# Expert network of a language-model block: expert weights as stationary operand, intermediate features in the partitions, and the values' high halves in one copy

## Chip, cores and metric

The kernel runs on one NeuronCore of a Trainium2 chip. The metric is the device time of one execution in microseconds (us), lower is better. The runs shown are of the same program on the same inputs.

## What is computed

One decoder block on 2 x 1024 tokens of width 256. The rows of an embedding table are gathered; layer norm, causal attention with 16 heads of 64 (rotary positions) and a residual add follow; then layer norm and a mixture of experts: 8 experts with 704 intermediate features, two per token.

```python
def _moe(hidden_states, router_w, gate_w, up_w, down_w):
    ...
    logits = x @ router_w.T
    probs = jax.nn.softmax(logits.astype(jnp.float32), axis=-1)
    top_w, top_idx = jax.lax.top_k(probs, TOP_K)
    ...
    g = jnp.einsum('th,eih->tei', x, gate_w)
    u = jnp.einsum('th,eih->tei', x, up_w)
    h = jax.nn.silu(g) * u
    y = jnp.einsum('tei,ehi,te->th', h, down_w, w_te)
    return y.reshape(B, S, Hd)
h = _L0_tok_ref(x, L0_tok_W)
h = h + _L0_attn_ref(_layernorm(h, axis=-1), L0_attn_wqkv, L0_attn_wo)
h = h + _L0_ffn_ref(_layernorm(h, axis=-1), L0_ffn_router_w, L0_ffn_gate_w, L0_ffn_up_w, L0_ffn_down_w)
```

## The kernel before

Everything is written by hand, one instruction stream for each engine, with semaphores between them (`wait_ge`, `then_inc`). Nothing reorders the work: each engine runs its instructions as written. To keep the accuracy of float32, an operand is split into two float16 halves, high (the rounded value) and low (the rest), and a product is three matmuls: high x high, high x low, low x high. In the code these are the pairs `(a, d)` = (0, 0), (0, 1), (1, 0), where `a` is the half of the activations and `d` that of the weights.

**Attention** (`attention`, line 174) works in 16 units, each of a sequence and a pair of heads, of 24 slots each. In a slot TensorE makes one piece of scores, ScalarE two exponentials of it (L425, L426), GpSimd the low half of the probabilities (L375). Projections, row maxima, weighted values and the output of other units are placed between by tables of slots relative to a unit (`QK_AT`, `MAX_AT`, `V_AT`, `VALUES_AT`, ...). The values of a unit are projected in slot -5 (`project_values`, L530) into one of two PSUM pairs of banks. ScalarE copies them to float16 in two halves of 512 columns, in slots -4 and -3 (`value_high`, L417), each behind the exponentials of its slot, and VectorE makes the low half in slot -2 (`value_low`, L695). The next use but one of the pairs, a piece of the row maxima (`max_piece`, L544), waits for it. DMAs and splitting of the expert weights (`part_high`, `part_low`) go on beside this.

**The experts** (`experts`, line 791): after router, ranks and a token table, tokens lie sorted by expert in 39 tiles of 128 slots (`NJ`), and the expert of a tile is known only at run time: it stands in `tile_expert`, and TensorE's sequencer loads it into a register (`value_load`, L1105 and L1125, a TENSOR_LOAD). All expert weights lie in SBUF as halves (`w`). The addresses of the weights of this expert are worked out by the sequencer in register instructions (FUSED_REGOPS in the profile, `ISA` in the listings of the order). For each tile j TensorE does, in this order:

- `hidden_transpose(j - 1)`, L1121: 6 float32 transposes of the hidden rows, behind a wait for them (`hh_ready`)
- `x_transpose(j + 1)`, L1101: 4 transposes of the gathered rows of x
- `gate_up(j)`, L1113: x is stationary, 128 tokens; the weights move, 352 columns at a time, two halves of the features in two banks. 24 matmuls; tokens come out in the partitions
- `down_proj(j - 1)`, L1132: 18 matmuls of 256 columns with the transposed hidden halves `hT` stationary. 5 full chunks of 128 features and one of 64 that is padded to 128

```python
for j in range(1, NJ):
    hidden_transpose(j - 1)
    if j + 1 < NJ:
        x_transpose(j + 1)
    gate_up(j)
    down_proj(j - 1)
```

ScalarE does silu from PSUM (L1003), the high half of the transposed hidden rows (L1010) and the copy of the transposed x (L997). VectorE does the product with up (L1251), the low half (L1258) and the scaling of the output (`y_scale`, L1265). GpSimd gathers the x rows of tile j + 4 (L956) and adds the scaled output rows to `out` in DRAM (`add`, L966), each add behind the landing of the one before. Between the first tile's gate and up and the loop stand 64 small matmuls that place the gates (`slot_gates`, L1092).

Of the kernel before, what the change touches and what calls it, by code (L numbers as in the profile page):

```python
# [8 lines left out]
ALU = mybir.AluOpType  # L9
# [8 lines left out]
P = 128  # L18
# [17 lines left out]
UP_COL, DOWN_COL = KC * FF, 2 * KC * FF  # L36
# [36 lines left out]
V_AT, VHIGH_AT, VLOW_AT = -5, (-4, -3), -2  # L73
# [100 lines left out]
def attention(nc, sbt, sem, h, ident, norm, ids, emb, wqkv, wo, rope_c, rope_s, wexp, wsplit):  # L174
    stats, mv, veps, std, rstd = norm
    ctx = ExitStack()
    with ctx:
# [213 lines left out]
        def _(act):  # L391
# [62 lines left out]
            for g in range(FIRST_SLOT, END_SLOT):  # L454
# [181 lines left out]
        def _(dve):  # L636
# [55 lines left out]
            def value_low(n):  # L692
                dve.wait_ge(vhi_ready, 2 * n + 2)
# [97 lines left out]
def experts(nc, sbt, sem, h, ident, norm, banks, router, wsplit, xtab, out):  # L791
    stats, mv, veps, std, rstd = norm
    ctx = ExitStack()
    with ctx:
# [3 lines left out]
        def sm(name):  # L798
            return sem(ctx, name)
# [55 lines left out]
        y_at = FF + FC * P  # L855
        ht_at = y_at + 2 * DM
        free_at = ht_at + FC * P
        sg = work[:, 0:FF]
        hh = work[:, FF:y_at]
        y_sb = work[:, y_at:ht_at].rearrange("p (b d) -> p b d", b=2)  # L860
        hT = work[:, ht_at:free_at].bitcast(F16).rearrange("p (a c) -> p a c", a=2)
        col_token = work[:, y_at:y_at + TOPK * NT * SLOT_TILES // 2].bitcast(F16).rearrange(
            "p (k t j) -> p k t j", k=TOPK, t=NT)
        col_end = y_at + TOPK * NT * SLOT_TILES // 2
        col_hot = work[:, col_end:col_end + TOPK * NT * SLOT_TILES // 2].bitcast(F16).rearrange(
            "p (k t j) -> p k t j", k=TOPK, t=NT)
        row_hot = xhl[:, NT // 2:NT].rearrange("p (k i) a d -> p k (i a d)", k=TOPK).rearrange("p k (t r) -> p k t r", t=NT)
        col_gate = work[:, free_at:free_at + TOPK * NT * SLOT_TILES].bitcast(F16).rearrange(
            "p (a k t j) -> p a k t j", a=2, k=TOPK, t=NT)
# [17 lines left out]
        g_ready, u_ready, sg_ready, hh_ready = sm("g_ready"), sm("u_ready"), sm("sg_ready"), sm("hh_ready")  # L887
        ht_tp, ht_hi, ht_lo, y_ready, y_scaled = sm("ht_tp"), sm("ht_hi"), sm("ht_lo"), sm("y_ready3"), sm("y_scaled")
# [3 lines left out]
        ht_ps = banks[2:4]  # L892
        g_ps = banks[4:6]
        u_ps = banks[6:8]
# [4 lines left out]
        ht_cols = [(0, 4 * P), (4 * P, FC * P)]  # L899
# [82 lines left out]
        def _(act):  # L982
# [17 lines left out]
            def silu(j):  # L1000
                act.wait_ge(g_ready, j + 1)
                for c in range(2):
                    last = nc.scalar.activation(sg[:, c * FH:(c + 1) * FH], g_ps[c][:, 0:FH], ACT.Silu,  # L1003
                                                scale=1.0 / W_SCALE)
                last.then_inc(sg_ready, 1)

            def hidden_high(j):
                act.wait_ge(ht_tp, j + 1)
                for c, (lo, hi) in enumerate(ht_cols):
                    nc.scalar.activation(hT[:, 0, lo:hi], ht_ps[c][:, 0:hi - lo], ACT.Copy).then_inc(ht_hi, 1)  # L1010
# [17 lines left out]
            silu(0)  # L1028
            for j in range(1, NJ):
                hidden_high(j - 1)  # L1030
                if j + 1 < NJ:
                    x_copy(j + 1)
                silu(j)
            hidden_high(NJ - 1)

        @block.tensor
        def _(pe):
# [66 lines left out]
            def gate_up(j):  # L1104
# [3 lines left out]
                for at, ps, ready in ((0, g_ps, g_ready), (UP_COL, u_ps, u_ready)):  # L1108
                    for kc in range(KC):
# [218 lines left out]
```

## Time and profile before

| | us |
|---|---|
| runs | 1071.85, 1071.66, 1066.69 |
| median | 1071.66 |
| profiled execution, whole | 1066.57 |
| its span, first to last instruction | 1064.8 |
| attention in it | to about 750 |
| router, ranks, table | about 750 to 797 |
| expert tiles | 797 to 1054 |

In that execution TensorE is busy for 852.9 us (80%), VectorE 665.7 (63%), GpSimd 599.1 (56%), ScalarE 535.7 (50%). "PE" is TensorE's array, "PEld" its weight loads, "PEldq" a row of its sequencer, "DVE" VectorE, "ACT" ScalarE, "POOL" GpSimd. L numbers are lines of the kernel before. The duration of a matmul's row includes its latency, and matmuls overlap: for a train of them the start times count.

### The profile page before, as it was taken

The page shows a single profiled execution, that of the slowest core. Times are in us where ns is not written, and L with a number is a line of the kernel's source. Part 1 is how long each engine was busy: PE and PEld are TensorE (multiplying, and loading weights), DVE is VectorE, ACT ScalarE, POOL GpSimd, SP SyncE. Part 2 cuts the span into 40 slices and gives each one's busy share as a digit, 9 for nine tenths or more (in the row PEclk, how much of TensorE's full clock was granted, in tenths as well). Part 3 has the DMA queues.
Part 4 walks back from the last instruction along what each step waited for, and adds up shares of the span by engine and source line. Part 5 has one row for each costly group of instructions (what it writes and reads, how often), then busy time and mean ns, then how long its engine had stood idle before and what let it go on. Part 6 is the DMA issues. An engine that isn't in the chain of part 4 may idle for free. (4 is left out here: it accounts for less than half of the span.)

```text
span 1064.8 us, 23861 instructions
## 1 busy us (share of the span) xinstructions
PE 852.9 (80%) x9133; PEld 608.3 (57%) x9133; DVE 665.7 (63%) x1011; ACT 535.7 (50%) x1183; POOL 599.1 (56%) x568
## 2 busy tenths in 40 slices
PE   1367696888888888888888888887419999999995
PEld 1133464556565665665665655664317777777773
DVE  5556585877779679679679679555763333333332
ACT  2115555657566666566566666667512333333331
POOL 6115565668578678678687687667022444333331
PEclk9678796999999999999999999899559999999998
DMA  4324333354434444344444344322696222222221
GB/s 148 99 81 130 112 92 108 98 140 121 128 113 133 114 122 134 113 124 133 111 125 134 101 136 124 104 71 89 242 401 242 41 41 45 46 42 41 41 36 20
DMA packets 82924, 119.08 MB, mean 112 GB/s; under 512 B 7840, under 2 KB 66336, under 8 KB 81664
## 3 DMA queue, kind: packets, MB, share of 16 engines
q1 hardware_dynamic: 74560, 105.22, 31.9%
q0 software_dynamic: 8256, 12.33, 6.4%
q8 instruction: 78, 1.28, 0.5%
q14 instruction: 30, 0.25, 0.1%
HBM read 73.29 MB, written 44.17 MB: 110 GB/s over the span
## 5 line engine op out<-in xcount | busy, mean ns | idle before, releaser
L375 POOL TENSOR_TENSOR probs<-p,probs 128x512 f16<-128x512 f32 (+3 forms) x384 | 387.5, 1026 | 199.6 <-ACT probs L426 193.9
L425 ACT ACTIVATE p<-st 128x512 f32<-128x512 f32 (+3 forms) x384 | 193.0, 503 | 205.7 <-PE st L569 124.4
L707 DVE TENSOR_REDUCE mx<-pair 128x2 f32<-128x1024 f32 (+1 forms) x192 | 181.3, 953 | 94.3 <-PE pair L547 90.5
L426 ACT ACTIVATE probs<-st 128x512 f16<-128x512 f32 (+3 forms) x384 | 194.4, 508 | 0.0
L564 PE MATMUL st<-stack 128*128 128x512 f16 (+3 forms) x384 | 130.8, 341 | 48.0 <-ACT probs L426 47.5
L544 PE MATMUL pair<-stack 128*128 128x512 f16 (+3 forms) x384 | 108.4, 346 | 55.1 <-DVE v L695 19.5
L1113 PE MATMUL bank<-w_experts,x_halves 128*128 x936 | 148.3, 316 | 0.7 <-ACT x_halves L997 0.7
L966 POOL DMA_INDIRECT out<-work,slot_token x39 | 61.6, 1579 | 154.6 <-DVE work L1265 154.6
L584 PEld LDWEIGHTS ctx<-v,probs 128*128 128x128 f16 x3456 | 127.5, 100 | 24.1 <-issue 6.3
L584 PE MATMUL ctx<-v,probs 128*128 128x65 f16 x3456 | 137.4, 197 | 3.9 <-DVE v L695 2.0
L566 PE MATMUL st<-aug 65*128 65x512 f16 (+3 forms) x384 | 130.5, 340 | 0.0
L1113 PEld LDWEIGHTS bank<-w_experts,x_halves 128*128 128x128 f16 x936 | 90.8, 99 | 46.3 <-issue 1.1
L1010 ACT ACTIVATE work<-bank 128x512 f16<-128x512 f32 x78 | 34.0, 488 | 140.2 <-PE bank L1121 140.2
L518 PE MATMUL pair<-xT,w 128*128 128x512 f16 x384 | 91.6, 390 | 8.9 <-DVE mx L707 6.8
L1251 DVE SCALAR_TENSOR_TENSOR work<-bank,work 128x352 f32<-128x352 f32 x78 | 37.3, 520 | 96.1 <-PE bank L1113 96.1
L544 PEld LDWEIGHTS pair<-stack 128*128 128x128 f16 x384 | 35.6, 101 | 90.3 <-DVE v L695 22.3
L1132 PE MATMUL bank<-w_experts,work 128*128 x702 | 83.0, 273 | 1.8 <-DVE work L1258 1.8
L701 DVE SCALAR_TENSOR_TENSOR part<-part 128x544 f16<-128x544 f32 x64 | 74.4, 1163 | 13.8 <-ACT part L434 12.9
L564 PEld LDWEIGHTS st<-stack 128*128 128x128 f16 x384 | 38.5, 100 | 76.0 <-ACT probs L426 69.1
L1132 PEld LDWEIGHTS bank<-w_experts,work 128*128 128x128 f16 x702 | 68.6, 98 | 13.1 <-issue 2.1
L380 POOL TENSOR_TENSOR rope_a<-rope_a,rope_b 128x512 f32<-128x512 f32 x32 | 53.5, 1673 | 37.3 <-DVE rope_b L685 37.3
L518 PEld LDWEIGHTS pair<-xT,w 128*128 128x128 f16 x384 | 36.4, 100 | 57.3 <-DVE mx L707 13.5
(148 smaller groups left out, 1296.0 us busy)
## 6 DMA issues: line engine op xcount, KB each, us to landing
part<-wexp SPq DMA_DIRECT2D x64, 272.0 KB, 3.3
w_split<-part SPq DMA_DIRECT2D x64, 272.0 KB, 2.6
w_experts<-w_split SPq DMA_DIRECT2D x8, 2176.0 KB, 19.2
qk_rows<-high SPq DMA_DIRECT2D x32, 256.0 KB, 2.4
qk_rows<-low SPq DMA_DIRECT2D x32, 256.0 KB, 2.5
stack<-qk_rows SPq DMA_DIRECT2D x32, 256.0 KB, 3.6
stack<-qk_rows SPq DMA_DIRECT2D x64, 128.0 KB, 3.5
aug<-qk_rows SPq DMA_DIRECT2D x32, 256.0 KB, 4.4
```

What stands on the lines that cost most here:

```text
L375: nc.gpsimd.tensor_tensor(p16[1][:, s // NPC, c:c + w], p32[:, s % RING, 0:w], p16[0][:, s // NPC, c:c + w], ALU.subtract).then_inc(plo_do ...
L425: nc.scalar.activation(p32[:, s % RING, 0:w], st_ps[s % 2][:, 0:w], ACT.Exp)
L426: nc.scalar.activation(p16[0][:, s // NPC, c:c + w], st_ps[s % 2][:, 0:w], ACT.Exp).then_inc(st_free, 1)
L518: mm = nc.tensor.matmul(ps[:, f, :], w16[:, d, kc, u, P * f:P * (f + 1)], xT[:, a, kc, tok:tok + 512], start=(kc == 0 and a == 0 and d == ...
L544: mm = nc.tensor.matmul(ps[:, hh, 0:w], stack[:, n % 3, 2 + hh, qt * P:(qt + 1) * P], stack[:, n % 3, hh, 512 * hf:512 * hf + w], start=Tr ...
L564: nc.tensor.matmul(ps[:, 0:w], stack[:, n % 3, hh, kt * P:(kt + 1) * P], stack[:, n % 3, 2 + hh, q:q + w], start=True, stop=False)
L566: mm = nc.tensor.matmul(ps[:, 0:w], aug[0:65, n % 2, 2 + hh, kt * P:(kt + 1) * P], aug[0:65, n % 2, hh, q:q + w], start=False, stop=(q != ...
L584: mm = nc.tensor.matmul(acc, p16[a][:, hh, c:c + P], v[:, d, n % 2, kt, hh, :], start=(kt == 0 and a == 0 and d == 0), stop=(kt == qt and ...
L701: nc.vector.scalar_tensor_tensor(part16[:, 1, :], part32[:], W_SCALE, part16[:, 0, :], ALU.mult, ALU.subtract).then_inc(part_low_ready, 1)
L707: nc.vector.reduce_max(mx[:, :, hf].rearrange("p (h q) -> p h q", h=2)[:, :, qt], pair_ps[PAIR["max", n, i] % 2][:, :, 0:w], AX.X).then_in ...
L1113: mm = nc.tensor.matmul(ps[c][:, 0:FH], xT[:, j % 2, a * KC + kc, :], w[:, bass.ds(e, 1), d, lo:lo + FH].rearrange("p o f -> p (o f)"), st ...
L1132: mm = nc.tensor.matmul(y_ps[:, 0:DM], hT[:, a, c * P:(c + 1) * P], w[:, bass.ds(e, 1), d, lo:lo + DM].rearrange("p o d -> p (o d)"), star ...
```

## The change

**Experts.** The operands of gate and up change places. The weights are stationary, in chunks of 128 features, and the transposed x moves, 128 tokens. The features come out in the partitions, which is what the down projection needs, so `hidden_transpose` and its PSUM banks are gone. The 704 features are 5 full chunks (`FULL`) and 64 more (`REST`) of gate and of up; the two rests share one chunk, so there are 11 chunks: the weights are laid out anew on the host, in the same number of bytes. The chunks go to three banks for a tile, twice (`gu_ps`), and `gate_up` has a wait more, on `hh_ready`. ScalarE and VectorE work on a tile in a wide part (4 chunks) and a rest of smaller ones, and take the high half from SBUF instead of PSUM. In the down projection the low half of the last 64 features lies in the free half of the last chunk's partitions, with the weights there twice: 17 matmuls in place of 18. `hT` has two buffers. The order of the streams changes with it: VectorE scales the output of tile j - 1 behind the hidden halves of tile j.

**Attention.** The two copies of the values' high half become one of 1024 columns in slot -4, and the low half moves to slot -3.

```diff
-UP_COL, DOWN_COL = KC * FF, 2 * KC * FF
+
+FULL = FF // P
+REST = FF - FULL * P
+GU = 2 * FF
+DOWN_COL = KC * GU
...
-V_AT, VHIGH_AT, VLOW_AT = -5, (-4, -3), -2
+V_AT, VHIGH_AT, VLOW_AT = -5, -4, -3
...
-            def value_high(n, f):
+            def value_high(n):
                 act.wait_ge(v_ready, n + 1)
-                source = pair_ps[PAIR["v", n, 0] % 2][:, f, :].rearrange("p (t h d) -> p t h d", t=4, h=2)
-                nc.scalar.activation(v[:, 0, n % 2, 4 * f:4 * f + 4, :, 0:D], source, ACT.Copy).then_inc(vhi_ready, 1)
+                source = pair_ps[PAIR["v", n, 0] % 2][:, :, :].rearrange("p f (t h d) -> p (f t) h d", t=4, h=2)
+                nc.scalar.activation(v[:, 0, n % 2, :, :, 0:D], source, ACT.Copy).then_inc(vhi_ready, 1)
...
-                for f in range(2):
-                    if unit_at(g, VHIGH_AT[f]) is not None:
-                        value_high(unit_at(g, VHIGH_AT[f]), f)
+                if unit_at(g, VHIGH_AT) is not None:
+                    value_high(unit_at(g, VHIGH_AT))
...
+        hT = work[:, ht_at:half_at + FC * P].bitcast(F16).rearrange("p (b a c) -> p b a c", b=2, a=2)
...
+        gu_ps = [banks[2 + 3 * b:5 + 3 * b] for b in range(2)]
...
+            def silu_first(j):
+                act.wait_ge(gu_ready, 3 * j + 1)
+                if j > 0:
+                    act.wait_ge(hh_ready, 2 * j)
+                nc.scalar.activation(sg[:, 0:4 * P], gu_ps[j % 2][0][:, :], ACT.Silu,
+                                     scale=1.0 / W_SCALE).then_inc(sg_ready, 1)
+
+            def silu_rest(j):
+                act.wait_ge(gu_ready, 3 * j + 3)
+                rest = gu_ps[j % 2][2]
+                nc.scalar.activation(sg[:, 4 * P:5 * P], rest[:, 0:P], ACT.Silu, scale=1.0 / W_SCALE)
+                nc.scalar.activation(sg[0:REST, 5 * P:6 * P], rest[REST:P, 2 * P:3 * P], ACT.Silu,
+                                     scale=1.0 / W_SCALE).then_inc(sg_ready, 1)
+
+            def hidden_high(j, i):
+                lo, hi = ((0, 4 * P), (4 * P, 6 * P))[i]
+                act.wait_ge(hh_ready, 2 * j + i + 1)
+                if j >= 2 and i == 0:
+                    act.wait_ge(y_ready, j - 1)
+                nc.scalar.activation(hT[:, j % 2, 0, lo:hi], hh[:, lo:hi], ACT.Copy).then_inc(ht_hi, 1)
...
+            for j in range(NJ):
+                silu_first(j)
+                silu_rest(j)
+                hidden_high(j, 0)
+                hidden_high(j, 1)
+                if j + 2 < NJ:
+                    x_copy(j + 2)
...
-                for at, ps, ready in ((0, g_ps, g_ready), (UP_COL, u_ps, u_ready)):
-                    for kc in range(KC):
-                        for a, d in ((0, 0), (0, 1), (1, 0)):
-                            for c in range(2):
-                                lo = at + kc * FF + c * FH
-                                mm = nc.tensor.matmul(ps[c][:, 0:FH], xT[:, j % 2, a * KC + kc, :],
-                                                      w[:, bass.ds(e, 1), d, lo:lo + FH].rearrange("p o f -> p (o f)"),
+                if j >= 2:
+                    pe.wait_ge(hh_ready, 2 * (j - 1))
+                chunks = (tuple(range(4)), tuple(range(FULL, FULL + 4)), (4, FULL + 4, 2 * FULL))
+                for bank, group in zip(gu_ps[j % 2], chunks):
+                    for i, c in enumerate(group):
+                        for kc in range(KC):
+                            for a, d in ((0, 0), (0, 1), (1, 0)):
+                                lo = kc * GU + c * P
+                                mm = nc.tensor.matmul(bank[:, i * P:(i + 1) * P],
+                                                      w[:, bass.ds(e, 1), d, lo:lo + P].rearrange("p o f -> p (o f)"),
+                                                      xT[:, j % 2, a * KC + kc, :],
                                                       start=(kc == 0 and a == 0 and d == 0), stop=(kc == KC - 1 and a == 1))
-                    mm.then_inc(ready, 1)
-
-            def hidden_transpose(j):
-                pe.wait_ge(hh_ready, j + 1)
-                for c in range(FC):
-                    mm = nc.tensor.transpose(ht_ps[c // 4][:, (c % 4) * P:(c % 4 + 1) * P], hh[:, c * P:(c + 1) * P], ident[:])
-                mm.then_inc(ht_tp, 1)
+                    mm.then_inc(gu_ready, 1)
...
+                for c in range(FULL):
                     lo = DOWN_COL + c * DM
                     for a, d in ((0, 0), (0, 1), (1, 0)):
-                        mm = nc.tensor.matmul(y_ps[:, 0:DM], hT[:, a, c * P:(c + 1) * P],
-                                              w[:, bass.ds(e, 1), d, lo:lo + DM].rearrange("p o d -> p (o d)"),
-                                              start=(c == 0 and a == 0 and d == 0), stop=(c == FC - 1 and a == 1))
-                mm.then_inc(y_ready, 1)
+                        nc.tensor.matmul(y_ps[:, 0:DM], hT[:, j % 2, a, c * P:(c + 1) * P],
+                                         w[:, bass.ds(e, 1), d, lo:lo + DM].rearrange("p o d -> p (o d)"),
+                                         start=(c == 0 and a == 0 and d == 0), stop=False)
+
+                lo = DOWN_COL + FULL * DM
+                nc.tensor.matmul(y_ps[:, 0:DM], hT[0:REST, j % 2, 0, FULL * P:FC * P],
+                                 w[0:REST, bass.ds(e, 1), 1, lo:lo + DM].rearrange("p o d -> p (o d)"), start=False, stop=False)
+                nc.tensor.matmul(y_ps[:, 0:DM], hT[:, j % 2, 0, FULL * P:FC * P],
+                                 w[:, bass.ds(e, 1), 0, lo:lo + DM].rearrange("p o d -> p (o d)"),
+                                 start=False, stop=True).then_inc(y_ready, 1)
...
             for j in range(1, NJ):
-                hidden_transpose(j - 1)
                 if j + 1 < NJ:
                     x_transpose(j + 1)
                 gate_up(j)
                 down_proj(j - 1)
-            hidden_transpose(NJ - 1)
             down_proj(NJ - 1)
...
+            def gated(j, i):
+                dve.wait_ge(sg_ready, 2 * j + i + 1)
+                ps = gu_ps[j % 2]
+                if i == 0:
+                    dve.wait_ge(gu_ready, 3 * j + 2)
+                    if j > 0:
+                        dve.wait_ge(ht_lo, 2 * j)
+                    last = nc.vector.scalar_tensor_tensor(hh[:, 0:4 * P], ps[1][:, :], 1.0 / W_SCALE, sg[:, 0:4 * P],
+                                                          ALU.mult, ALU.mult)
+                else:
+                    nc.vector.scalar_tensor_tensor(hh[:, 4 * P:5 * P], ps[2][:, P:2 * P], 1.0 / W_SCALE,
+                                                   sg[:, 4 * P:5 * P], ALU.mult, ALU.mult)
+                    last = nc.vector.scalar_tensor_tensor(hh[0:REST, 5 * P:6 * P], ps[2][0:REST, 2 * P:3 * P], 1.0 / W_SCALE,
+                                                          sg[0:REST, 5 * P:6 * P], ALU.mult, ALU.mult)
                 last.then_inc(hh_ready, 1)
...
+            def hidden_low(j, i):
+                dve.wait_ge(ht_hi, 2 * j + i + 1)
+                if i == 0:
+                    last = nc.vector.tensor_tensor(hT[:, j % 2, 1, 0:4 * P], hh[:, 0:4 * P], hT[:, j % 2, 0, 0:4 * P],
+                                                   ALU.subtract)
+                else:
+                    nc.vector.tensor_tensor(hT[:, j % 2, 1, 4 * P:5 * P], hh[:, 4 * P:5 * P], hT[:, j % 2, 0, 4 * P:5 * P],
+                                            ALU.subtract)
+                    last = nc.vector.tensor_tensor(hT[REST:P, j % 2, 0, 5 * P:6 * P], hh[0:REST, 5 * P:6 * P],
+                                                   hT[0:REST, j % 2, 0, 5 * P:6 * P], ALU.subtract)
                 last.then_inc(ht_lo, 1)
...
-            for j in range(1, NJ):
-                hidden_low(j - 1)
-                gated(j)
-                y_scale(j - 1)
-            hidden_low(NJ - 1)
+            for j in range(NJ):
+                gated(j, 0)
+                gated(j, 1)
+                hidden_low(j, 0)
+                hidden_low(j, 1)
+                if j > 0:
+                    y_scale(j - 1)
```

How TensorE's stream stands in the tiles. First before, from the last transposes of x ahead of a later tile's gate and up; `ISA` rows are register instructions, `bank` is PSUM, `w_experts` the weights, `x_halves` the transposed x.

```order
L1101 MATMUL bank<-ident16b,xT_rows 128x128 x3
L1105 TENSOR_LOAD tile_expert
L1105 ISA x2
L1106 REGISTER_ALU
L1113 ISA [waits x_ready,w_ready]
L1113 MATMUL bank<-w_experts,x_halves 128x352
L1113 ISA
L1113 MATMUL bank<-w_experts,x_halves 128x352
L1113 ISA
L1113 MATMUL bank<-w_experts,x_halves 128x352
L1113 ISA
L1113 MATMUL bank<-w_experts,x_halves 128x352 x3
```

Four register instructions stand with six matmuls, and this comes four times a tile: 16 with 24. The same place in the changed kernel:

```order
L1109 MATMUL bank<-ident16b,xT_rows 128x128 [waits x_ready,x_loaded3]
L1109 MATMUL bank<-ident16b,xT_rows 128x128 x3
L1113 TENSOR_LOAD tile_expert
L1113 ISA x2
L1114 REGISTER_ALU
L1124 ISA [waits hh_ready,x_ready,w_ready]
L1124 MATMUL bank<-x_halves,w_experts 128x128
L1124 ISA
L1124 MATMUL bank<-x_halves,w_experts 128x128 x2
```

The last four rows come 22 times a tile (the waits only in the first): 44 register instructions with 66 matmuls. The down projection before, whose pattern the change leaves as it is (12 register instructions a tile in both):

```order
L1125 TENSOR_LOAD tile_expert
L1125 ISA x2
L1132 ISA [waits y_scaled,ht_lo]
L1132 MATMUL bank<-w_experts,work 128x256
L1132 ISA
L1132 MATMUL bank<-w_experts,work 128x256 x2
```

The pair of register instructions with one matmul and then two is the pattern that gate and up take on.

ScalarE's stream in attention, around the values (`v`), before:

```order
L426 ACTIVATE probs<-st 128x512
L417 ACTIVATE v<-pair 128x8x64
L425 ACTIVATE p<-st 128x384
L426 ACTIVATE probs<-st 128x384
L417 ACTIVATE v<-pair 128x8x64
L425 ACTIVATE p<-st 128x256
```

and in the changed kernel:

```order
L430 ACTIVATE probs<-st 128x512
L421 ACTIVATE v<-pair 128x16x64
L429 ACTIVATE p<-st 128x384
L430 ACTIVATE probs<-st 128x384
L429 ACTIVATE p<-st 128x256
```

The second copy's share now stands ahead of the exponentials of the slot of 384 columns.

## Rows read from the trace of the kernel before

**Rows 1.** Stretches: length, busy PE PEld DVE ACT POOL (instructions), PE clock, DMA share, GB/s
```profile
811.00:1047.00 236.00, 236.00 (x1910) 183.03 (x1908) 90.24 (x184) 80.27 (x184) 92.26 (x71) 1.00 0.26 44
420.00:431.00 11.00, 8.03 (x128) 6.07 (x125) 6.92 (x10) 8.78 (x20) 10.73 (x10) 1.00 0.41 118
431.00:437.00 6.00, 5.06 (x52) 3.65 (x53) 2.96 (x5) 2.01 (x6) 2.17 (x4) 0.72 0.55 144
```

**Rows 2.** Chain of waits, expert stage: start us, us, what
```profile
797.25 5.98 PE bank L1113 x24
...
902.16 3.58 PE bank L1113 x24
905.74 1.97 PE bank L1132 x18
907.71 0.66 PE bank L1121 x6
908.36 0.22 PE bank L1101 x4
```

**Rows 3.** Source lines, tile at 901 us: count: ns min/median/max, first to last start
```profile
L1113 PEldq FUSED_REGOPS  x16: 46/46/46, 901.4 to 903.4; - x16
...
L1125 PEldq TENSOR_LOAD <-tile_expert x1: 298/298/298, 903.5 to 903.5; - x1
...
L1132 PEldq FUSED_REGOPS  x12: 46/46/60, 904.3 to 905.7; - x12
...
L1105 PEldq TENSOR_LOAD <-tile_expert x1: 298/298/298, 907.0 to 907.0; - x1
...
L1113 PEldq FUSED_REGOPS  x16: 46/46/46, 907.8 to 909.9; - x16
```

**Rows 4.** Source lines, register instructions of two other tiles
```profile
L1113 PEldq FUSED_REGOPS  x16: 46/46/46, 927.2 to 929.0; - x16
...
L1132 PEldq FUSED_REGOPS  x12: 46/46/60, 929.9 to 931.5; - x12
...
L1113 PEldq FUSED_REGOPS  x16: 46/46/46, 1004.2 to 1006.2; - x16
...
L1132 PEldq FUSED_REGOPS  x12: 46/46/60, 1007.0 to 1008.5; - x12
```

**Rows 5.** Source line L1132, the last down projection
```profile
L1132 PEldq FUSED_REGOPS  x12: 46/46/60, 1051.2 to 1052.6; - x12
```

**Rows 6.** Timeline, the projection of the values: start us, us, instructions
```profile
424.33 2.84 PE L530 MATMUL pair<-w,xT 128*128 128x128 f16 x48
```

**Rows 7.** Timeline, the gate sums
```profile
803.07 1.78 PE L1092 MATMUL bank<-work,x_halves 128*128 128x39 f16 x64
```

**Rows 8.** Groups by form, 811 to 1047 us: busy us, mean ns of one, idle before
```profile
L1113 PEld LDWEIGHTS bank<-w_experts,x_halves 128*128 128x128 f16 x888 | 85.4, 98 | 41.8
...
L1258 DVE TENSOR_TENSOR work<-bank,work 128x512 f16<-128x512 f32 x37 | 25.6, 692 | 29.5 <-ACT work L1010 29.5
```

**Rows 9.** Chain of waits, the end of the span
```profile
1046.83 1.98 PE bank L1132 x18
...
1049.60 3.80 DMA out<-work,slot_token
...
1054.24 1.55 POOL out L966
```

**Rows 10.** Values: timeline; then who waited for L695; then ACT line L412
```profile
428.67 0.61 ACT L417 ACTIVATE v<-pair 128x512 f16<-128x512 f32 x1
...
429.89 0.65 ACT L417 ACTIVATE v<-pair 128x512 f16<-128x512 f32 x1
...
430.57 1.23 DVE L695 TENSOR_TENSOR v<-pair,v 128x1024 f16<-128x1024 f32 x1 [2.22 <-ACT v L417]
...
  PE pair L544: 16.9, 12
...
L412 ACT ACTIVATE high<-rope_a x32: 1056/1057/1057, 34.0 to 663.2; 128x1024 f16<-128x1024 f32 x32
```

More of the change, by code:

```diff
@@ L886, in experts @@
         xt_tp, x_ready = sm("xt_tp"), sm("x_ready")
-        g_ready, u_ready, sg_ready, hh_ready = sm("g_ready"), sm("u_ready"), sm("sg_ready"), sm("hh_ready")
-        ht_tp, ht_hi, ht_lo, y_ready, y_scaled = sm("ht_tp"), sm("ht_hi"), sm("ht_lo"), sm("y_ready3"), sm("y_scaled")
+        gu_ready, sg_ready, hh_ready = sm("gu_ready"), sm("sg_ready"), sm("hh_ready")
+        ht_hi, ht_lo, y_ready, y_scaled = sm("ht_hi"), sm("ht_lo"), sm("y_ready3"), sm("y_scaled")
         xt_ps = banks[0][:, :].bitcast(F16)
         y_ps = banks[1]
-        ht_ps = banks[2:4]
-        g_ps = banks[4:6]
-        u_ps = banks[6:8]
+        gu_ps = [banks[2 + 3 * b:5 + 3 * b] for b in range(2)]
         xt_rows_ps = [banks[i][:, :].bitcast(F16) for i in range(2)]
@@ L1244, in _ @@
                 last.then_inc(gate_hots, 1)
-            nc.vector.memset(hh[:, FF:FC * P], 0.0).then_inc(pad_zero, 1)
-            def gated(j):
-                dve.wait_ge(sg_ready, j + 1)
-                dve.wait_ge(u_ready, j + 1)
-                for c in range(2):
-                    last = nc.vector.scalar_tensor_tensor(hh[:, c * FH:(c + 1) * FH], u_ps[c][:, 0:FH], 1.0 / W_SCALE,
-                                                          sg[:, c * FH:(c + 1) * FH], ALU.mult, ALU.mult)
-                last.then_inc(hh_ready, 1)
@@ L1255, in hidden_low @@
-            def hidden_low(j):
-                for c, (lo, hi) in enumerate(ht_cols):
-                    dve.wait_ge(ht_hi, 2 * j + c + 1)
-                    last = nc.vector.tensor_tensor(hT[:, 1, lo:hi], ht_ps[c][:, 0:hi - lo], hT[:, 0, lo:hi], ALU.subtract)
+            nc.vector.memset(hh[REST:P, FULL * P:FC * P], 0.0).then_inc(pad_zero, 1)
+            def gated(j, i):
[12 more added lines that the diff above has]
+                                                          sg[0:REST, 5 * P:6 * P], ALU.mult, ALU.mult)
+                last.then_inc(hh_ready, 1)
@@ L1266, in y_scale @@
                                         ALU.mult).then_inc(y_scaled, 1)
-            gated(0)
             dve.wait_ge(gates_ready, 1)
@@ L1302 @@
     wqkv = np.concatenate([*halves, w_v.reshape(P, NP_, KC, P)], 3)
-    def up_layout(w):
-        return np.asarray(w).transpose(0, 2, 1).reshape(E, KC, P, FF).transpose(0, 2, 1, 3).reshape(E, P, KC * FF)
-    down = np.pad(np.asarray(L0_ffn_down_w).transpose(0, 2, 1), ((0, 0), (0, FC * P - FF), (0, 0)))
-    down = down.reshape(E, FC, P, DM).transpose(0, 2, 1, 3).reshape(E, P, FC * DM)
+    gate, up = (np.asarray(w).transpose(0, 2, 1) for w in (L0_ffn_gate_w, L0_ffn_up_w))
+    gate_up = np.concatenate([gate[:, :, :FULL * P], up[:, :, :FULL * P], up[:, :, FULL * P:], gate[:, :, FULL * P:]], 2)
+    gate_up = gate_up.reshape(E, KC, P, GU).transpose(0, 2, 1, 3).reshape(E, P, KC * GU)
+    down = np.asarray(L0_ffn_down_w).transpose(0, 2, 1)
+    down = np.concatenate([down, down[:, FULL * P:]], 1).reshape(E, FC, P, DM).transpose(0, 2, 1, 3).reshape(E, P, FC * DM)
     arrays = {
@@ L1315 @@
         "router": np.asarray(L0_ffn_router_w).T.reshape(KC, P, E).transpose(1, 0, 2).reshape(P, KC * E),
-        "wexp": np.concatenate([up_layout(L0_ffn_gate_w), up_layout(L0_ffn_up_w), down], 2),
+        "wexp": np.concatenate([gate_up, down], 2),
         "rope_c": rope_c,
```

45 lines of the change are left out of this document (11 added, 34 removed).

## The prediction

> **What bounds the kernel now.** I read the chain of waits first, because it says which engine each stage hangs on. In the expert stage (811 to 1047 us) TensorE is busy for all 236 us at full clock [rows 1]. The chain never leaves it: one tile costs 3.58 us of gate and up matmuls, 1.97 of down projection, 0.66 of hidden transposes and 0.22 of transposes of x, together 6.43 us [rows 2], and 38 steps of this follow on the first tile. So what counts is TensorE's time per tile, and the diff seems to cut it. The second view I read is the rows of TensorE's sequencer (PEldq), which the busy share leaves out. The expert is known only at run time, so addresses in `w` come from a register, and each new one costs a register instruction (FUSED_REGOPS; `ISA` in the listing). Their own 46 ns is not their price; their spacing is. In one tile 16 of them start between 901.4 and 903.4, and 12 between 904.3 and 905.7 [rows 3]; two other tiles have 1.8 and 2.0 us for 16, 1.6 and 1.5 for 12 [rows 4]. Six stretches, 10.3 us for 78 intervals: **0.132 us for each register instruction with the one to three matmuls behind it**. Before, 24 matmuls are thus issued in 2.1 us and executed in 3.58, so nobody sees it. The sequencer's account of a tile: 28 x 0.132 = 3.7; from each load of the expert's number (TENSOR_LOAD) to the first register instruction 0.85 (907.0 to 907.8 [rows 3], taken at the upper end of its rounding) and 0.75 (903.5 to 904.3 [rows 3], its lower end). That makes 5.3; the other 1.1 lie between the last register instruction of down and the next TENSOR_LOAD (905.8 to 907.0 [rows 3]), where the program waits for the hidden rows ahead of their transposes. It has 1 us to spare.
>
> **The change on TensorE's array.** Gate and up go from 24 matmuls of 352 columns to 66 of 128. The nearest row of such a train with a new weight load for each is the projection of the values: 48 in 2.84 us [rows 6], less the last one's own latency 0.22, over 47 intervals: 55.8 ns. 66 x 0.0558 = 3.68, +0.10. Down goes from 18 to 17 matmuls of 256 columns: 17 x 1.97/18 = 1.86, -0.11. The hidden transposes go: -0.66. Sum 5.76 a tile, 0.66 less than now.
>
> The row of 55.8 ns speaks against a rule of the Trainium skill: its page "TensorE: Matmul & The Clock Gate", section "Back-to-back issue gap", gives about 81 ns for each matmul of N = 128 in a sustained stream of loads and matmuls. By that the 66 would take 5.35 us. The row decides for 55.8, and the rule stands with the third rival.
>
> **The change on the sequencer.** Every chunk and k half of gate and up has two new addresses for three matmuls, so 44 register instructions stand where 16 stood; down keeps 12. I price them at the same 0.132: down's pattern before (one matmul, then two) is exactly the new pattern of gate and up. That matmuls without a register instruction cost the sequencer little shows in the gate sums, 64 with 64 loads in 1.78 us [rows 7]. And that the sequencer does set the pace when the array is hungry is seen in the last down projection, where the array waited: its 12 register instructions still take 1.4 us [rows 5], 0.127 each. A tile then costs the sequencer 0.1 (the wait instruction ahead of the transposes of x, an estimate: no more than the 0.13 of a register instruction) + 0.85 + 0.1 (a new wait, on `hh_ready`, by the same) + 44 x 0.132 (5.81) + 0.75 + 12 x 0.132 (1.58) = **9.2 us**, against 5.76 on the array. The sequencer becomes the bound; the pause at the transposes goes, and the account has left it out already. 9.2 - 6.43 = 2.8; times 38: **+106 us**. The first tile (5.98 us for its gate and up now, part of it at the low clock [rows 2]) keeps its columns and gets the 44 too, 5.8: +0.6 allowed.
>
> **What could be late next.** ScalarE and VectorE do the work on the hidden features, and no instruction of theirs is wider than 512; with VectorE's 0.69 for that width [rows 8] as the bound for both, ScalarE's six take at most 4.1 us a tile and VectorE's seven 4.8. Both end under 9.2, and the hidden halves of a tile are wanted only after the gate and up of the next one. All costed at nothing; were the sequencer no bound, they would still lie under 5.76. The scattered adds of the output wait for each other: issue to next issue 4.64 us at the end (1049.60 to 1054.24 [rows 9]), also covered. At the tail this chain shows. Before, the last add is issued 7.4 us after the end of the last gate and up matmuls (1046.83 to 1054.24 [rows 9]). Now VectorE does the output scale of the tile before behind the last hidden halves: down of that tile ends 2.7 us after those matmuls (0.65 + 11 x 0.132 + the last matmuls), the scale and issue add 1.0, and the last add follows 4.64 later, at 8.4: +1.0.
>
> **The values' high half.** ScalarE copies it in two pieces with the exponentials of a slot between: 428.67 to 430.54 is 1.87 us, then VectorE takes 1.23, and TensorE, which needs the pair of banks, waits 1.41 in each of 12 units, 16.9 us in all [rows 10]. One copy of 1024 elements takes 1.06 from SBUF [rows 10]; I take 1.05, and 0.82 us less per unit. VectorE idles there now (2.22 us [rows 10]), so the low half moves ahead with it. The exponentials now wait for the whole copy, 0.45 later, but those of the following slot come earlier, and the next unit's first scores hang on TensorE, not on them. 13 units (the last one too) x 0.82 = **-10.7 us**. Bounds: 0 if something else is late (the exponentials), and 20 if the short gap also spares the clock, which falls to the low level behind it as it does in this unit (0.72 over 431 to 437 us [rows 1]).
>
> **Sum.** +106 + 0.6 + 1.0 - 10.7 = +97. The profiled execution took 1066.6 us, so it gives 1163. The shown runs have a median 5 us above the profiled one (two of three at 1071.7); I allow 4 of that: **1167 us**. Own range: at the fastest stretch (0.120) the tile costs 8.5, +80, and with -20 for attention 1128; at the slowest (0.145) 9.9, +133, and with nothing from attention and +5 for the runs 1206. All corners at once are unlikely: 1132 to 1205.
>
> **Rivals.**
> *Register work is hidden.* If the 0.132 is slack (the sequencer idling since its queue is fed well enough) and 46 ns is the true cost, 44 take 2.0 us and the array is the bound: 38 x -0.66 = -25, attention -11: 1031. For it: in all of the stage the sequencer was ahead, so it may have had no need to hurry. Against: the last down projection, with a hungry array, keeps 0.127 [rows 5]. It decides on this side as soon as a register instruction costs under 0.071 us: the array's 5.76 less the sequencer's other 1.8 (0.1 + 0.85 + 0.1 + 0.75), over 56. Chance 0.09, of which 0.01 for a cost so near that point that it ends in a draw.
> *Register-addressed loads cost more.* The address now sits in the weight load; no row shows one. Bound below: nothing, as with the matmuls. Bound above: each of the 66 costs what a register instruction does, 66 x 0.132 = 8.7 more: +330 on top, near 1500; a third of that gives 1275. Against: matmuls with a register address and no new register instruction cost nothing visible. I take nothing. Chance 0.04 for over 1205.
> *Loads are the bound.* If register work is hidden but the array waits for each load's 98 ns [rows 8], gate and up take 66 x 0.098 = 6.5, the tile 8.7: +87 - 11, so 1143, inside my range for another reason. Against: the 55.8 ns. Chance 0.03. By the Trainium skill's 81 ns of that page and section, an estimate: tile 7.4, some 1094; the trace's train does not agree with it.
> *The clock falls.* The array would be active for 5.5 of 9.2 us. At the low level 13,312 columns take 11.1 us a tile: +178 - 11, 1234. For it: the clock falls in attention behind a wait of 1.4 us [rows 1, 10]. Against: the new gaps are tens of ns, 1 us at most, and attention held full clock from 420 to 431 us with TensorE "busy" 8.0 of 11 [rows 1]. Chance 0.03.
>
> **Chances.** Sequencer-bound as forecast 0.81, of which some 0.03 falls outside 1132 to 1205; with the 0.03 of the loads the range holds 0.81. Faster by over 0.5% (5 us, about what a measurement here can tell from nothing) is the first rival: 0.08, with 0.01 for no difference. All else is slower: 0.91.
>
> **What would show it.** In the changed profile: tiles 9.2 us apart; register instructions of the new gate and up line 44 a tile, spaced 0.12 to 0.14, right through; TensorE's matmuls with gaps before every register instruction and the idle put down to issue; granted clock still full; ACT and DVE far from busy; TensorE's wait for the values' low half in attention near 0.6 instead of 1.4. I am wrong if the tiles stand at 5.8 us, if matmuls come evenly every 56 ns, or if the clock row shows the low level in the stage.

## The result and the profile after

The changed kernel takes 1156.95 us (median of four runs, 1155.45 to 1160.51) against 1070.51 before on the same chip (also four runs, 1066.69 to 1071.85): ratio 1.082, interval [1.078, 1.086]. The profiled execution took 1156.35 us with a span of 1154.4, that of before 1064.8: 89.6 us more.

The span is cut at two starts of gate and up's load of the expert number. Source lines of the kernel before, then of the change (count: ns min/median/max, first to last start):

```profile
L1105 PEldq TENSOR_LOAD <-tile_expert x39: 295/300/487, 796.0 to 1041.8; - x39
```
```profile
L1113 PEldq TENSOR_LOAD <-tile_expert x39: 296/300/490, 781.2 to 1128.9; - x39
```

Up to the first tile 14.8 us are gained (796.0 to 781.2). The 38 steps of the expert stage take 347.7 in place of 245.8: 101.9 us more, 9.15 a tile on average where 6.47 stood. (The first step holds no down projection in either kernel and is shorter; tile times of the experiments below are such averages over 38 where they are read from the loads, and single steady tiles where from a chain.) What follows the last load takes 25.5 instead of 23.0: +2.5. Together +89.6.

The chain of waits of the change, for one tile (start us, us, what; answers to [rows 2]):

```profile
900.38 2.26 PE bank L1124 x25
902.64 0.07 issue
902.71 3.69 PE bank L1124 x41
906.40 0.61 issue
907.01 1.84 PE bank L1138 x15
908.85 0.21 PE bank L1143
909.06 0.21 PE bank L1145
909.28 0.22 PE bank L1109 x4
909.50 0.10 issue
909.61 1.42 PE bank L1124 x15
```

From 900.38 to 909.61 is one tile, 9.23 us, and no other engine is in the chain. The 66 matmuls of gate and up take 6.0 us for the 8448 columns that took 3.58 [rows 2] when they came as 24 x 352. The source lines of the same tile show by what (answers to [rows 3]):

```profile
L1124 PEld LDWEIGHTS bank<-x_halves,w_experts x66: 95/96/99, 900.4 to 906.1; 128*128 x66
L1124 PE MATMUL bank<-x_halves,w_experts x66: 219/227/228, 900.4 to 906.2; 128*128 128x128 f16 x66
L1124 PEldq FUSED_REGOPS  x44: 46/46/46, 900.3 to 906.0; - x44
...
L1138 PEldq FUSED_REGOPS  x10: 46/46/60, 906.9 to 908.1; - x10
```

44 register instructions start between 900.3 and 906.0, 43 intervals of 0.133 us, and the last weight load starts 0.1 behind the last of them. The windows of the change, first the expert stage, then attention (length, busy PE PEld DVE ACT POOL, clock, DMA share, GB/s; answers to [rows 1]):

```profile
785.00:1128.00 343.00, 315.08 (x3316) 239.18 (x3315) 106.12 (x264) 101.13 (x227) 90.83 (x70) 1.00 0.21 45
...
200.00:690.00 490.00, 422.54 (x5274) 292.79 (x5272) 382.45 (x459) 319.13 (x727) 370.48 (x349) 0.98 0.43 124
```

TensorE reads 92% busy in the expert stage, since each matmul's 219 ns overlaps the next one's and spans most gaps. The clock is at full speed, and VectorE and ScalarE are busy for under a third.

In attention, the source lines of the values' halves in the change (answers to [rows 10]):

```profile
L421 ACT ACTIVATE v<-pair x16: 1027/1032/1033, 78.7 to 691.3; 128x1024 f16<-128x1024 f32 x16
...
  PE pair L547: 3.8, 12
```

and, of the kernel before over the whole span, who waited for the low halves, and its window of attention:

```profile
  PE pair L544: 19.5, 15
...
  PE ctx L584: 2.0, 1
...
200.00:690.00 490.00, 418.58 (x5127) 289.16 (x5126) 375.83 (x451) 313.31 (x719) 362.74 (x338) 0.96 0.42 123
```

TensorE's wait for the low halves fell from 19.5 us to 3.8 in all, and its granted clock rose from 0.96 to 0.98 over the same stretch.

### The profile page after: what moved, and what is told of

The parts are those of the page before. It is cut to its first block and busy times, and to the rows that moved or that the text cites. A ratio compares the mean times of both kernels' runs of the same rounds, so it can differ in the third digit from the quotient of the medians.

```text
span 1154.4 us, 27857 instructions
## 1 busy us (share of the span) xinstructions
PE 917.8 (80%) x10498; PEld 655.1 (57%) x10498; DVE 677.9 (59%) x1089; ACT 552.5 (48%) x1206; POOL 597.2 (52%) x568
## 5 line engine op out<-in xcount | busy, mean ns | idle before, releaser
L379 POOL TENSOR_TENSOR probs<-p,probs 128x512 f16<-128x512 f32 (+3 forms) x384 | 385.3, 1024 | 185.0 <-ACT probs L430 181.7
L1124 PE MATMUL bank<-x_halves,w_experts 128*128 128x128 f16 x2574 | 231.5, 225 | 5.3 <-issue 0.9
L1124 PEld LDWEIGHTS bank<-x_halves,w_experts 128*128 x2574 | 179.9, 97 | 56.9 <-issue 16.1
L547 PE MATMUL pair<-stack 128*128 128x512 f16 (+3 forms) x384 | 104.6, 336 | 40.4 <-DMA stack<-qk_rows 12.5
L587 PEld LDWEIGHTS ctx<-v,probs 128*128 128x128 f16 x3456 | 124.4, 99 | 21.5 <-issue 4.5
L587 PE MATMUL ctx<-v,probs 128*128 128x65 f16 x3456 | 134.4, 195 | 2.3 <-DVE v L698 0.7
L1263 DVE SCALAR_TENSOR_TENSOR work<-bank,work 128x512 f32<-128x512 f32 x39 | 27.0, 691 | 159.1 <-PE bank L1124 159.0
L1138 PE MATMUL bank<-w_experts,work 128*128 x585 | 71.7, 274 | 24.9 <-issue 24.1
L704 DVE SCALAR_TENSOR_TENSOR part<-part 128x544 f16<-128x544 f32 x64 | 72.0, 1124 | 21.1 <-ACT part L438 20.2
L1138 PEld LDWEIGHTS bank<-w_experts,work 128*128 128x128 f16 x585 | 53.1, 97 | 39.4 <-issue 32.3
L1009 ACT ACTIVATE work<-bank 128x128 f32<-128x128 f32 x39 | 10.8, 278 | 120.5 <-PE bank L1124 120.5
## 6 DMA issues: line engine op xcount, KB each, us to landing
w_experts<-w_split SPq DMA_DIRECT2D x8, 2176.0 KB, 19.5
```

The costliest lines, as they stand in the source:

```text
L379: nc.gpsimd.tensor_tensor(p16[1][:, s // NPC, c:c + w], p32[:, s % RING, 0:w], p16[0][:, s // NPC, c:c + w], ALU.subtract).then_inc(plo_do ...
L547: mm = nc.tensor.matmul(ps[:, hh, 0:w], stack[:, n % 3, 2 + hh, qt * P:(qt + 1) * P], stack[:, n % 3, hh, 512 * hf:512 * hf + w], start=Tr ...
L587: mm = nc.tensor.matmul(acc, p16[a][:, hh, c:c + P], v[:, d, n % 2, kt, hh, :], start=(kt == 0 and a == 0 and d == 0), stop=(kt == qt and ...
L704: nc.vector.scalar_tensor_tensor(part16[:, 1, :], part32[:], W_SCALE, part16[:, 0, :], ALU.mult, ALU.subtract).then_inc(part_low_ready, 1)
L1124: mm = nc.tensor.matmul(bank[:, i * P:(i + 1) * P], w[:, bass.ds(e, 1), d, lo:lo + P].rearrange("p o f -> p (o f)"), xT[:, j % 2, a * KC + ...
L1138: nc.tensor.matmul(y_ps[:, 0:DM], hT[:, j % 2, a, c * P:(c + 1) * P], w[:, bass.ds(e, 1), d, lo:lo + DM].rearrange("p o d -> p (o d)"), st ...
```

## The experiments

Theory: TensorE's sequencer, at 0.132 us for each address register, sets the tile. Its rivals are the loads of the array, the clock, the new orientation itself, and the TENSOR_LOADs. Five of the kernels below ran once and have one time, without an interval; the others have a ratio against the kernel before on the same chip.

**The addresses fixed.** In the changed kernel, gate and up and the down projection read expert 0, so the kernel leaves out the choice of the expert:

```diff
-w[:, bass.ds(e, 1), d, lo:lo + P].rearrange("p o f -> p (o f)"),
+w[:, 0, d, lo:lo + P],
```

> The changed kernel, with every weight of the expert stage at a fixed address (expert 0's for all tiles): the 46 register instructions of gate and up and the 12 of the down projection go, matmuls, tiles and waits stay. It leaves out the choice of the expert. Theory (the instruction queue of TensorE is the bound, 132 ns for each register instruction): a tile falls from 9.20 us to what the array needs, about 5.8, so 1156 - 38 x 3.4 = about 1027 us. If the loads of the array were the bound, or the clock, a tile stays at 9.2 or falls by a few tenths at most: 1140 to 1156. If half of the time is register work and half loads, 1090.

1041.92 us, beside 1073.59 for the kernel before. Its loads (source line) and chain of waits:

```profile
L1113 PEldq TENSOR_LOAD <-tile_expert x39: 296/302/496, 787.6 to 1015.8; - x39
```
```profile
904.75 3.69 PE bank L1124 x66
908.44 1.64 PE bank L1138 x15
910.08 0.21 PE bank L1143
910.29 0.22 PE bank L1145
910.50 0.22 PE bank L1109 x4
910.73 3.69 PE bank L1124 x66
```

A tile takes 6.00 us, not 9.15. The same 66 loads and matmuls run in 3.69, and no issue time stands in the chain: loads, clock and orientation are out as causes. The edit takes out the 44 register instructions of gate and up and the 12 of the down projection, and leaves the TENSOR_LOADs. The time is 15 us over the forecast: the tile took 5.98 by this chain (904.75 to 910.73) and not 5.8, 7 us over 38 tiles, and the first load came 6.4 us later than in the change's profile, behind work that the edit does not touch.

**Half of gate and up's addresses fixed** (`w[:, 0, 0, lo:lo + P] if d == 0 else` the old operand; the choice of the expert is left out for these halves):

> The changed kernel with the high halves of the gate and up weights alone at a fixed address (expert 0's): 22 of the 44 addresses of a tile's gate and up remain register work. It leaves out the choice of the expert for these halves. Theory: a dose response of 22 x 0.132 = 2.9 us for each tile, tile 6.3 us, 1156 - 38 x 2.9 = about 1046 us, a little over the array's 5.8. If the cost lay in the TENSOR_LOADs and the waits and not in the number of register instructions: 1150. If the loads of the array were the bound: no change.

1060.07 us; chain of waits:

```profile
901.38 3.94 PE bank L1124 x66
905.32 0.01 issue
905.32 1.82 PE bank L1139 x15
907.14 0.21 PE bank L1144
907.36 0.21 PE bank L1146
907.57 0.22 PE bank L1109 x4
907.79 3.23 PE bank L1124 x54
```

6.41 us a tile (901.38 to 907.79) against 9.23 with 22 more register instructions: 0.128 us each (0.122 by the averages of all steps, 6.46 and 9.15). The forecast tile was 6.3 (the loads of the expert number run from 789.7 to 1035.2). The time is 14 us over its forecast of 1046: 6 from the tile, and 8.5 since the first load came that much later than in the change's profile, in a stage that the edit does not touch. The queue still sets this tile, by a little: it is 0.43 us longer than the array's 5.98, of which 0.25 lie in gate and up (3.94 for 3.69) and 0.18 in the down projection (1.82 for 1.64).

**The kernel before with fixed addresses** (the same edit in its two lines):

> The kernel before with every weight of the expert stage at a fixed address (expert 0's). It leaves out the choice of the expert. Theory: its queue has 1.2 us to spare in a tile and the chain of hidden values and waits sets 6.42 us, so a tile gets 0 to 0.4 us shorter: 1055 to 1066 us. Rival (register work is part of every tile of the kernel before as well, because it stands ahead of a matmul that the array waits for): 28 x 0.132 = 3.7 us less is impossible under an array of 5.5 or so, but 0.9 us less would be seen: 1031 us.

1067.24 us beside 1073.59, but single runs of before spread over that much. Its span is 1064.6 against 1064.8 of the profile before, and its loads start from 796.0 to 1041.6, as before: 6.46 us a tile where 6.47 stood. Its 28 register instructions a tile cost nothing that can be seen; 0 to 0.4 us a tile was forecast.

**The kernel before with more register work.** The same 24 matmuls, with

```diff
+                nc.tensor.reg_mov(again, e)
...
+                                nc.tensor.reg_add(again, again, 1)
+                                nc.tensor.reg_sub(again, again, 1)
+                                e = nc.tensor.snap(again, min_val=0, max_val=E - 1)
```

the last three ahead of each matmul of gate and up.

> The kernel before, same matmuls and shapes, its expert number passed through register instructions ahead of each of the 24 moves of gate and up: about 24 addresses at 0.132 and 23 single register instructions at about 0.09, 5.3 us of queue in place of 2.1. Theory: the queue becomes the bound of this kernel too, 0.1 + 0.85 + 5.3 + 0.1 + 0.75 + 1.58 = 8.7 us a tile, 1066 + 38 x 2.3 = about 1153 us, from register work alone. Rival (the new orientation of the matmuls, 66 loads of 128 x 128 in a tile, made the changed kernel slow and register work is hidden): 1066 to 1075.

1253.26 us: the direction of the theory, and 100 us over its forecast. Its source lines show the missed price:

```profile
L1116 PEldq FUSED_REGOPS  x23: 149/149/155, 1001.5 to 1008.5; - x23
```

The added work was fused into a longer instruction, 149 ns busy and not 46, and with the single one behind it a pair takes 7.0/22 = 0.32 us, where I had put 0.225. 24 x 0.32 = 7.7 in place of the 2.1 of the 16 plain ones, on a queue of 5.48 (6.42 less its pause): 11.1 us, and 11.15 were measured (loads from 799.9 to 1223.6). That came after the fact, so a half dose was forecast with that price, the added work `if at == 0` alone:

> The kernel before with the added register work of before_more_regs in the 12 moves of gate alone; the matmuls are those of before. The price is known now from that run's trace: a pair of a fused instruction (149 ns busy) and a single one (32 ns) stands 0.320 us after the pair ahead of it. Queue of a tile: 6.42 less the 0.94 that it pauses now = 5.48, less the 16 plain ones (2.11), plus 12 x 0.320 (3.84) and 8 plain ones (1.06): 8.27 us a tile, 1066.6 + 38 x 1.85 = 1137 us. Rival (the large rise of before_more_regs came from a stall that comes with its chain of values and not from the length of the queue, so that it would not halve): 1200 or more, or under 1100.

1139.60 us, and the tile is 8.29 (its loads):

```profile
L1107 PEldq TENSOR_LOAD <-tile_expert x39: 296/299/491, 797.9 to 1113.0; - x39
```

1137 and 8.27 were expected. Without one changed matmul, register work alone turns the kernel before from array-bound to queue-bound, at the price read from the spacing in the run ahead. The added instructions are of a longer kind, so this bears out the queue as a bound and the way of pricing it; the 0.13 itself is borne out by the half dose in the change.

**One load of the expert number** for both projections (`e = expert_of.pop(j)` in the down projection):

> The changed kernel, with the down projection taking the expert's number from the register that gate and up loaded, so that one of the two TENSOR_LOADs of a tile goes with the 0.75 us up to its first address. Theory (every 0.1 us of the queue is 0.1 us of the tile): 9.20 - 0.75 + 0 = 8.45 us a tile, 1157 - 28 = about 1129 us, ratio 1.055 to before. Rival (the load is hidden beside the matmuls that still run): 1155 to 1157.

1134.74 us, ratio 1.061 [1.058, 1.065]: 22 us by the ratios, 24.2 by the spans. Loads from 782.7 to 1105.1 make 8.48 a tile, where 8.45 was forecast. Its chain of waits:

```profile
902.52 4.21 PE bank L1126 x48
906.74 0.01 issue
906.75 1.72 PE bank L1126 x18
908.47 1.77 PE bank L1140 x15
```

The 0.61 of issue between the two projections is gone. So the second load is a smaller part of the same queue; the medians give some 6 us less than forecast, the spans 4.

**The attention part alone**, on the kernel before:

```diff
-V_AT, VHIGH_AT, VLOW_AT = -5, (-4, -3), -2
+V_AT, VHIGH_AT, VLOW_AT = -5, -4, -3
```

with the single copy of the change.

> The kernel before with the attention part of the change alone: one 1032 ns copy of the values' high halves in place of two, and the low halves one slot earlier. Theory (the two parts of the change are apart, and the attention part gave 14.8 to 16.7 us up to the expert stage): 1070.5 - 16 = about 1055 us, ratio 0.985. Rival (part of the earlier start of the expert stage came from the other code's layout or queue around it, or is given back in the expert stage): 1060 to 1066. My own price ahead of the result was 10.7 us: 1060.

1055.46 us, ratio 0.987 [0.984, 0.990]: 13.8 us less by the ratio, 13.3 by the medians. And the expert part alone, the changed kernel with the values as before:

> The changed kernel with the values' high halves in two copies as before (and the low halves in the slot of before), the expert part of the change alone. Theory (the two parts add up: the queue of TensorE sets the expert stage whenever it begins): 1157 + 14 = about 1171 us, ratio 1.096. Rival (the parts share something, such as the expert weights' arrival that the expert stage waits for): 1157 to 1163.

1170.91 us, ratio 1.0965 [1.094, 1.099], against 1.082 with both: 15.6 us. The two parts add up.

Two more kernels ask what in the copy it was. First the single copy, with the low halves left in slot -2:

> The kernel before with the single copy of the values' high halves, but the low halves left in slot -2, where they stand before. It tells apart what the gain in attention comes from. Theory A (the wait of TensorE for the low halves fell from 1.41 us to 0.3 us in a unit because they are written a slot earlier): most of the gain is missing, 1066 to 1070 us. Theory B (the copy itself, two of about 0.63 us and their overheads made into one of 1.03 us on ScalarE, whose queue of exponentials TensorE waits for): most of the gain is there, 1056 to 1060 us.

1055.15 us, ratio 0.986 [0.983, 0.988]. Then both copies kept, one right behind the other, `VHIGH_AT = (-4, -4)`:

> The kernel before with its two copies of the values' high halves (0.61 and 0.65 us) one right behind the other in slot -4, and no exponential between them. It tells apart two readings of the 14 us: Theory A (TensorE waits for the end of the last copy, and the exponential between the two copies is what delayed it): the span of the copies falls from 1.87 to about 1.3 us, 0.57 of the 0.84 us that the single copy gives, so two thirds of 14 us, 1059 to 1062 us. Theory B (it is ScalarE's whole work that counts, 0.23 us less in a unit with one copy, and exponentials are late otherwise): nothing, 1066 to 1070 us.

1053.09 us, ratio 0.987 [0.985, 0.990], no less a gain than the single copy, and 6 us more than was forecast at best (1059). Timeline and who waited for the low halves in it:

```profile
423.18 1.10 ACT L417 ACTIVATE v<-pair 128x512 f16<-128x512 f32 x2
...
  PE pair L544: 4.0, 13
```

Two copies back to back span 1.10 us, where 1.3 was assumed, one 1.03, and the two with exponentials between them 1.87 [rows 10]. Neither the merging nor the earlier slot of VectorE counts, but that no exponential stands between the halves.

Where the gain lies can be read from equal work in two profiles: from the start of one projection of the values to the start of a later one, in the kernel before and in the one with the attention part alone (windows, then TensorE's waits in them, one for the low halves and one for ScalarE's exponentials):

```profile
219.00:702.00 483.00, 413.47 (x5077) 286.45 (x5076) 367.71 (x442) 308.37 (x710) 354.23 (x333) 0.96 0.42 122
PE pair L544 <- DVE v L695: 16.9, 12, 1.4
PE st L564 <- ACT probs L426: 33.2, 48, 1.2
```
```profile
219.50:687.10 467.60, 403.32 (x5078) 278.74 (x5076) 364.64 (x442) 306.52 (x698) 349.40 (x333) 0.98 0.43 126
PE pair L543 <- DVE v L694: 1.8, 12, 0.2
PE st L563 <- ACT probs L426: 41.7, 54, 1.6
```

The stretch is 15.4 us shorter. The same matmuls are busy for 10.2 us less, at a granted clock of 0.98 for 0.96, and TensorE is idle for 5.2 us less (69.5 to 64.3). The wait for the low halves shrank by 15.1, but that for the exponentials grew by 8.5. So by this reading two thirds of the gain are the clock's and one third is waiting saved. That the shorter wait is what raised the clock is likely, but no run shows it apart.

**A version that keeps the new orientation and sheds the register work.** One load of the number, and VectorE copies the high halves of gate and up two tiles ahead to a fixed place (in `h`, free by then), from which TensorE reads them without a register:

```diff
+                nc.vector.tensor_copy(w_at[:, j % 2, :], w[:, bass.ds(e, 1), 0, 0:KC * GU].rearrange("p o f -> p (o f)")
+                                      ).then_inc(w_copied, 1)
...
+                                                      w_at[:, j % 2, lo:lo + P] if d == 0 and j >= 2 else
                                                       w[:, bass.ds(e, 1), d, lo:lo + P].rearrange("p o f -> p (o f)"),
```

> The changed kernel with one TENSOR_LOAD a tile, and with VectorE copying the high halves of the tile's gate and up weights (128 x 2816) to a fixed place two tiles ahead, from the third tile on, so that 22 of 44 addresses need no register work; results stay. Theory: the queue of a tile is 9.20 - 0.75 - 2.9 = 5.55 us, under the array's 5.97 (the tile with all addresses fixed), and VectorE has 3 us of work a tile to which a copy of 1 to 3 us comes: a tile of 6.0 us if the copy stays beside it, 1157 - 38 x 3.2 = about 1036 us, which is faster than both kernels. Rival (the copy stands in VectorE's queue between the hidden values and the down projection's wait, or it shares a port): 6.4 to 7.5 us a tile, 1050 to 1092 us.

1040.39 us, where 1036 was forecast, ratio 0.974 [0.971, 0.976]: faster than both kernels, and than the attention part alone (0.987). Its window, one line of its chain of waits and the source line of the copy:

```profile
811.00:1000.00 189.00, 189.00 (x2762) 173.82 (x2760) 117.24 (x252) 84.44 (x191) 101.27 (x64) 1.00 0.28 46
...
906.05 3.69 PE bank L1129 x66
...
L1297 DVE COPY h<-w_experts x37: 893/894/896, 792.6 to 1008.3; 128x2816 f16 x37
```

TensorE is busy throughout, the train of 66 is back at 3.69 us, and the loads from 780.6 to 1011.9 make 6.09 a tile. The copy costs VectorE 0.89 us a tile and delays nobody: VectorE is busy for 117 of 189 us, and TensorE has no idle time in them.

## Why the prediction held, and where it did not

**The bound moves to the sequencer: held.** Tiles 9.15 us apart on average, 9.23 in the tile shown, 9.2 forecast. The fixed addresses, the half dose in the change and the two doses in the kernel before show it from both sides. The price of 0.132 read from [rows 3 to 5] came back as 0.133 in the trace and as 0.128 in the dose. By the Trainium skill, page "Perfetto Trace Analysis", section "Sequencer-only Instruction (DRAIN, etc)", the profiler reports such an instruction's execution alone, and not the fetch, wait and update around it. The trace agrees in so far as the rows are not the price: 44 x 46 ns are 2.0 us, and they take 5.8. What fills the rest of each 0.133 no run separates. One sign of the list hardly showed: the chain puts only 0.07 and 0.61 us of the tile down to issue, as the 219 ns rows of the matmuls cover the gaps between their starts.

**The array at 5.76: 0.2 too low, without effect here.** Its train of 66 is exact (3.69 for 3.68, in the fixed-address run). Down was put at 17 matmuls of equal length, 1.86; 15 take 1.64, but the last two 0.21 and 0.22, 2.07 in all. Behind a queue of 9.2 it was covered; it sets the tile in the versions that are array-bound. The rival "Loads are the bound" is out: the train, a load for each matmul, runs at 55.9 ns. The Trainium skill's 81 ns (page "TensorE: Matmul & The Clock Gate", section "Back-to-back issue gap") would make it 5.35 us, an estimate; the measured 3.69 decides.

**Steps and ends: one step too many.** 38 x 2.8 and 0.6 for the first tile were put at +106.6; it was +101.9. The tile is right, but only 37 of the steps hold a whole one. These are the second tile's loads before and in the change:

```profile
L1105 PEldq TENSOR_LOAD <-tile_expert x1: 307/307/307, 804.6 to 804.6; - x1
```
```profile
L1113 PEldq TENSOR_LOAD <-tile_expert x1: 308/308/308, 789.4 to 789.4; - x1
```

The first step took 8.6 and now 8.2, so the +0.6 of the first tile did not come either, and the other 37 went from 6.41 to 9.18: +102.3, less 0.4. The tail, put at +1.0, gave +2.5.

**Attention: the mechanism in part, and near the size partly by luck.** The forecast was 13 x 0.82 = -10.7. The stage gave -14.8 in the profile, and 13.8 and 15.6 in the two kernels that isolate it. Three steps missed. "TensorE's wait near 0.6" fell to 3.8/12 = 0.3, 15.7 us less over all units. The exponentials, put at nothing late, cost TensorE 8.5 us more in the equal stretches above. And the clock, which stood only in the upper bound, goes with the larger part of the gain: 10.2 us of shorter matmuls beside 5.2 of idle time saved. One term was too high and another left out, and they partly cancel. I had also given the gain to the single copy; it comes from the exponentials no longer standing between the halves.

**The allowance for the runs: not needed.** 4 us were added since the shown runs of before lay above its profiled one; the median of the change lies 0.6 above its own. The misses of the terms all have one sign: expert stage and tail 3.2 (104.4 for 107.6), attention 4.1, allowance 3.4, in all the 10 us between 1167 and 1157.

**The other rivals.** "Register work is hidden" fell with the fixed addresses in the change, though it is true of the kernel before. "Register-addressed loads cost more" fell with the dose: it took out 22 register instructions and 44 loads with a register address, and saved no more than the 22 instructions cost, so the other 22 loads cost nothing to see. "The clock falls": the window reads 1.00.

## What to carry to other kernels

Before cutting matmuls into more and smaller ones, count what each needs from its sequencer, and price it by the spacing of such instructions and not by their busy time: here 28 more of them a tile (56 for 28) cost 2.8 us net, in a change that had made the array's own work 0.45 us shorter (6.43 to 5.98). An operand whose place is known only at run time can be copied to a fixed place by an engine with time to spare. And where one engine waits for the last of several pieces, look first at what stands between the pieces in the queue.

## What the runs showed of the hardware

- A fused register instruction with the added work takes 149 ns, the plain one 46; with a single one (32 ns) behind it, a pair stands 0.32 us after the last. The plain one stands 0.13 us after the last, with one or two matmuls between.
- In the array-bound tile, the last two matmuls of the down projection (256 columns; one of them over 64 rows) take 0.21 and 0.22 us in the chain, the fifteen ahead of them 0.109 each. What delays them was not tried.
- VectorE copied 128 x 2816 fp16 in 0.894 us, 0.32 ns a column. By the Trainium skill, page "VectorE: DVE Perf Modes", section "The perf-mode tier table (the rule you actually need)", a copy of a 16-bit type within SBUF has the 4x tier (bf16, 693 ns for 2048 elements, 0.34 ns each); the row, in fp16, fits that.
- The granted clock stayed at 1.00 from 785 to 1128 us of the change, with a pause of TensorE of 0.61 us in the tile shown.
